# A decoder block's mixer: running sums of two sequences as 0/1 matmuls, plain-number biases, token-major inputs and a new order

## The diff under test

For sequences 2 and 3 (`BY_TOKEN = 2`) everything between the projections and the head mix lies with the tokens on partitions. Four scans of VectorE give way to four float32 matmuls with 0/1 matrices (`run_rows`, `ends_rows`, `past_rows`), each followed by a copy or two exponentials of ScalarE, and a transpose turns the result back. The rank's row offset, formerly the bias tile of the Relu, becomes a third matmul of every unit (`before` by `half`); that bias and those of the rounding and epsilon steps are plain numbers now. The square of the sign is a step of its own (`nonzeros`). x, ctx and the output are laid out by token in memory. A table of 384 KB more is loaded (`tok`). `ORDER` is replaced throughout.

```diff
+            def chunk_caps(self, g):
+                self.st.done(self.e.tensor_scalar(grow[:, c], grow[:, c], HOP_MAX, 1.0, ALU.min, ALU.max))
+                self.st.done(self.e.tensor_scalar(shed[:, c], shed[:, c], 1.0, 1.0 / HOP_MAX, ALU.min, ALU.max))
+                self.capped[g] = self.st.done(
+                    self.e.tensor_tensor(shed[:, c], shed[:, c], ecar[:, c], ALU.mult))
+            def settle(self, g):
+                self.st.done(self.e.tensor_tensor(settled[:, c], summed[:, c], ecar[:, c], ALU.mult))
+                self.e.tensor_tensor(seed_rows[:, c], settled[:, c], grow[:, c], ALU.mult)\
+                    .then_inc(m[g].sem("seeds_ready"), 1)
+            def carry_by_token(self, g):
+                self.st.done(self.e.tensor_tensor(carried[:, c], carried[:, c], shed[:, c], ALU.mult))
+                self.e.tensor_tensor(final_rows[:, c], settled[:, c], carried[:, c], ALU.add)\
+                    .then_inc(m[g].sem("seeds_ready"), 1)
...
-                for n in range(3):
-                    st.done(g_.memset(eps_sb[:, n:n + 1], EPS[n]))
...
-                st.done(a.activation(w, in_, ACT.Ln, bias=eps_sb[:, eps:eps + 1], scale=scale))
+                st.done(a.activation(w, in_, ACT.Ln, bias=EPS[eps], scale=scale))
...
+                if g == BY_TOKEN:
+                    a.activation(rise[:, c], cc[:, c], ACT.Exp).then_inc(m[g].sem("shrink_ready"), 1)
+                    a.activation(ecar[:, c], cc[:, c], ACT.Exp, scale=-1.0).then_inc(m[g].sem("ecar_ready"), 1)
...
+                if g == BY_TOKEN:
+                    a.activation(grow[:, c], wide(TURN_BANK[g], which), ACT.Exp)
+                    a.activation(shed[:, c], wide(TURN_BANK[g], which), ACT.Exp, scale=-1.0)\
+                        .then_inc(m[g].sem("fade_ready"), 1)
...
+            def scan_copy(g, n, out_):
+                a.wait_ge(*m[g].at("scan_made", n))
+                return copy(out_[:, cols(which)], wide(TURN_BANK[g], which))
...
-                a.wait_ge(q["signs_made"], 2 * u + 1)
-                a.activation(nonzeroT[:, n, :], signT[:, n, :], ACT.Square).then_inc(q["signs_made"], 1)
+
+            def nonzeros(u):
+                n = u % MARKS
+                a.wait_ge(q["signs_made"], u + 1)
+                a.activation(nonzeroT[:, n, :], signT[:, n, :], ACT.Square).then_inc(q["nonzeros_made"], 1)
...
-                a.activation(barredT[:, u % MARKS, :], ps_rank[:, RANK_AT], ACT.Relu, bias=rank_from)\
+                a.activation(barredT[:, u % MARKS, :], ps_rank[:, RANK_AT], ACT.Relu, bias=1.0 - TOPK)\
...
+            def sum_rows(g, rows, over, made, n=1):
+                t.wait_ge(*m[g].at(made, n))
+                mm(wide(TURN_BANK[g], which), rows, over[:, cols(which)]).then_inc(m[g].sem("scan_made"), 1)
+            def sum_dt(g):
+                sum_rows(g, run_rows, dt_, "dt_ready")
+            def sum_chunks(g):
+                sum_rows(g, ends_rows, cc, "cc_ready")
+            def sum_state(g):
+                sum_rows(g, run_rows, lifted, "vin_ready")
+            def sum_carry(g):
+                sum_rows(g, past_rows, seed_rows, "seeds_ready")
...
                 mm(ps_rank[:, RANK_AT], by_sign[:, :], signT[:, n, :], stop=False)
+                mm(ps_rank[:, RANK_AT].rearrange("p (j s) -> p j s", j=HG), before[:, :],
+                   half[:, :].unsqueeze(1).broadcast_to([P, HG, S]), start=False, stop=False)
...
-    per_core = {'x': arr('x').reshape(CORES, SB, S, D), 'ctx': arr('ctx_1024').reshape(CORES, SB, S, D)}
+    per_core = {'x': arr('x').reshape(CORES, SB, S, D).transpose(0, 2, 1, 3),
+                'ctx': arr('ctx_1024').reshape(CORES, SB, S, D).transpose(0, 2, 1, 3)}
```

More of the change, by code:

```diff
@@ L74 @@
 C_COS, C_SIN, C_HD, C_HM, C_BO = 0, 128, 256, 264, 280
-C_RANK = C_BO + D
-C_N = C_RANK + 1
+C_N = C_BO + D
+K_COS, K_SIN, K_DTB, K_RUN, K_ENDS, K_PAST = (D * j for j in range(6))
+K_N = 6 * D
 W_Q, W_K, W_OUT_T, W_OUT, W_V, W_O = (D * j for j in range(6))
@@ L95, in tables, with token_tables @@
     return c
+def token_tables(dt_bias):
+    half = DH // 2
+    inv = (1.0 / np.float32(10000.0) ** (np.arange(0, DH, 2, dtype=np.float32) / np.float32(DH))).astype(np.float32)
+    freqs = np.arange(S, dtype=np.float32)[:, None] * inv[None, :]
+    ch = np.arange(P)
+    sign = np.where(ch % DH < half, -1.0, 1.0).astype(np.float32)
+    source, token = np.arange(S)[:, None], np.arange(S)[None, :]
+    same, ends = source // CHUNK == token // CHUNK, source % CHUNK == CHUNK - 1
+    run = same & (source <= token)
+    upto = ends & (source >= CHUNK) & (source // CHUNK <= token // CHUNK)
+    past = ends & (source // CHUNK < token // CHUNK)
+    return np.concatenate([np.cos(freqs).astype(np.float32)[:, ch % half],
+                           np.sin(freqs).astype(np.float32)[:, ch % half] * sign[None, :],
+                           np.broadcast_to(dt_bias[None, :], (P, D)), run, upto, past], axis=1).astype(np.float32)
 def head_masks():
@@ L127 @@
[L127 to L166, removed]
@@ L172 @@
-    scores.29 weigh.23 bar_rest.23 rank.24 signs.24 top.109 top.103 top.105 ffn_out.0 times_v.23 turn_gaps.25 weigh.24
-    falls.25 out_mean.0 normalise.2 gaps.27 falls.26 top.106 highs.28 top.107 exps.23 barred.24 scores_copy.29
-    ctx_copy.2 signs.25 out_sum.0 barred.25 exps.24 inverse.2 falls.27 out_offset.0 gaps.28 falls.28 gaps.29
-    bar_rest.24 rank.25 idle.13 idle.14 turn_gaps.26 times_v.24 weigh.25 bar_rest.25 rank.26 on_turn.1 scores.30
-    signs.26 out_spread.0 barred.26 exps.25 out_rstd.0 signs.27 exps.26 scores_copy.30 barred.27 out.0 signs.28
@@ new lines @@
+    chunk_cum.0 warm.2 decays.0 x_turn.0 chunk_decay.0 idle.0 state.0 xT_copy.0 mk.0 chunk_exps.0 rms.1 bias.0 seed.0
+    gate_sigmoid.0 carry_cum.0 xs.1 carry.0 mk_copy.0 bias_copy.0 mix.0 v_attn_copy.0 squares.2 xs_turn.1 raw_start.0
+    gated.0 xn.1 project_out.0 first_raw.0 rms.2 clip_xn.1 mixer_sum.0 warm.3 warm.4 mixer_rstd.0 ctx_turn.1 conv.1
+    first_scores.0 mixer_offset.0 xs.2 x1.0 top.0 x1_turn.0 falls.0 x1T_copy.0 conv_exp.1 top.1 project_q.0 idle.1
+    conv_cap.1 q_first.0 top.2 conv_sigmoid.1 scores.1 xs_turn.2 silu.1 top.3 scores_copy.1 q_second.0 highs.1
@@ new lines @@
+    project_dt.1 gaps.0 lows.1 xn.2 project_values.1 top.4 ctxT_copy.1 scores.2 dt_exp.1 clip_xn.2 v_copy.1 top.5
+    turn_gaps.0 dt_cap.1 scores_copy.2 rope.1 top.6 signs.0 scores.3 softplus.1 q_third.0 conv.2 cum.1 scores_copy.3
+    q_fourth.0 cap_cum.1 vin.1 nonzeros.0 highs.2 decay.1 chunk_cum.1 scores.4 top.8 conv_exp.2 chunk_decay.1
+    project_kv.1 conv_cap.2 rank.0 top.12 scores_copy.4 weigh.0 decays.1 lows.2 top.9 idle.2 chunk_exps.1 barred.0
+    conv_sigmoid.2 scores.5 top.7 bar_rest.0 project_gate.1 state.1 scores_copy.5 seed.1 gaps.1 exps.0 carry_cum.1
@@ new lines @@
+    gate_exp.1 highs.4 k_copy_high.1 carry.1 lows.4 turn_gaps.1 top.16 scores.6 k_copy_low.1 gate_cap.1 mix.1 top.20
+    silu.2 mixer_residual.1 gate_sigmoid.1 top.10 mx_copy.1 project_dt.2 scores_copy.6 gated.1 signs.1 v_attn_copy.1
+    falls.1 top.13 project_out.1 nonzeros.1 rank.1 dt_exp.2 falls.2 top.14 times_v.0 mixer_sum.1 idle.3 mixer_mean.1
+    dt_cap.2 mixer_spread.1 scores.7 top.11 barred.1 idle.4 top.15 mixer_rstd.1 gaps.2 ctx_turn.2 top.17 scores_copy.7
+    weigh.1 softplus.2 mixer_offset.1 gaps.3 x1.1 bar_rest.1 highs.6 turn_gaps.2 exps.1 quantise_w1.0 x1_turn.1 top.24
@@ new lines @@
+    sum_dt.2 signs.2 x1T_copy.1 top.28 nonzeros.2 project_q.1 cum_copy.2 weigh.2 top.18 q_first.1 rank.2 q_second.1
+    lows.6 barred.2 top.29 q_third.1 bar_rest.2 turn_gaps.3 q_fourth.1 top.21 scores.8 ctxT_copy.2 project_values.2
+    falls.3 top.22 scores_copy.8 project_kv.2 signs.3 falls.4 v_copy.2 top.25 cap_cum.2 exps.2 sum_chunks.2 rope.2
+    nonzeros.3 top.19 scores.9 k_copy_low.2 top.26 weigh.3 times_v.1 scores_copy.9 top.23 times_v.2 v_attn_copy.2
+    decays.2 highs.8 rank.3 lows.8 gaps.4 project_gate.2 top.32 barred.3 scores.10 gaps.5 chunk_exps.2 turn_gaps.4
@@ new lines @@
+    top.27 vin.2 scores_copy.10 top.30 signs.4 scores.11 gate_exp.2 bar_rest.3 nonzeros.4 rank.4 top.31 exps.3 gaps.6
+    top.36 scores_copy.11 weigh.4 barred.4 k_copy_high.2 chunk_caps.2 idle.5 highs.10 turn_gaps.5 top.40 bar_rest.4
+    sum_state.2 signs.5 times_v.3 top.44 nonzeros.5 scores.12 state_copy.2 falls.5 rank.5 top.33 exps.4 project_vT.0
+    scores_copy.12 settle.2 weigh.5 barred.5 top.34 vT_copy.0 bar_rest.5 turn_gaps.6 idle.6 top.37 falls.6 sum_carry.2
+    top.45 signs.6 scores.13 gaps.7 nonzeros.6 rank.6 top.38 carry_copy.2 gate_cap.2 carry.2 barred.6 top.41
@@ new lines @@
+    gate_sigmoid.2 turn_gaps.7 times_v.4 top.35 signs.7 top.39 scores_copy.13 gaps.8 turn_final.2 nonzeros.7 rank.7
+    highs.12 exps.5 lows.10 lows.12 mixer_residual.2 final_copy.2 top.48 barred.7 scores.14 turn_gaps.8 top.52 weigh.6
+    signs.8 gaps.9 mix.2 scores_copy.14 top.42 rank.8 nonzeros.8 falls.7 mx_copy.2 bar_rest.6 top.46 times_v.5 gated.2
```

(159 more changed lines are left out.)

157 lines of the change are left out of this document (72 added, 85 removed).

## What the kernel has to compute

```python
# x, ctx: 32 sequences x 128 tokens x 128 channels, float32; 16 heads of 8
def mixer(x):                                    # chunks of 32 tokens
    xc = silu(causal_depthwise_conv(rmsnorm(x), K=4) + conv_b)
    dt_raw, v, gate_raw = split(xc @ in_proj_w, 3)
    dt = clip(softplus(dt_raw + dt_bias), 0.001, 2.0); gate = sigmoid(gate_raw)
    v_in = rope(v) * dt
    L = clip(cumsum_in_chunk(-dt), -20, 0);  L_st = L - max(L)
    chunk_out = exp(L_st) * cumsum_in_chunk(exp(-L_st) * v_in)
    cum_decay = clip(cumsum_over_chunks(L[last]), -80, 0)
    ncd = clip(cum_decay - max(cum_decay), -20, 0)
    carries = cumsum(shift(chunk_out[last] * exp(-ncd))) * exp(ncd)
    final = chunk_out + carries * exp(L)
    return x + (head_mix(final) * gate) @ out_proj_w
def xattn(x, ctx):                               # 16 heads, 128 queries x 128 keys
    s = q @ k.T / sqrt(8)
    s = s where it is among the 32 largest of its row, else -inf
    return softmax(s) @ v @ Wo + bo
x = layernorm(x + mixer(x)); x = layernorm(x + xattn(x, ctx))
x = layernorm(x + ffn(x))                        # 512 hidden, quantised to 8 bits
```

## Baseline

| | before |
|---|---|
| median of 3 runs (all cores, slowest) | 129.99 us (129.19 to 130.34) |
| span of the profiled execution | 128.1 us (cores 126.8 to 128.1 us) |
| TensorE matmul busy | 112.5 us (88%) |
| VectorE busy | 112.1 us (88%) |
| ScalarE busy | 106.4 us (83%) |
| GpSimd busy | 83.6 us (65%) |
| mean granted TensorE clock, core 0 to 7 | 0.988 to 1.000 of full speed |

### One profiled run, no edit

One profiled execution on the slowest core, in us unless ns is written; L12 is line 12 of the kernel. 1 busy time (PEld: TensorE's weight loads), 2 busy tenths in 40 slices (PEclk: granted clock), 3 DMA queues, 4 the chain that ended last, 5 costly groups with the idle time before them and its releaser, 6 DMA issues.

```text
span 128.1 us, 3290 instructions; the slowest of 8 cores (126.8 to 128.1 us)
## 1 busy us (share of the span) xinstructions
PE 112.5 (88%) x772; PEld 86.3 (67%) x772; DVE 112.1 (88%) x728; ACT 106.4 (83%) x350; POOL 83.6 (65%) x191
## 2 busy tenths in 40 slices
PE   6776899987998989898999999999989999999960
PEld 4454467854765678767868588777777977887640
DVE  5437579799999999979999999999999999998543
ACT  4365968999889999978997898999889999899532
POOL 6823655588998899987988767377647666651010
PEclk9999999999999999999999999999999999999998
DMA  3783000000000000000000000000000000100001
GB/s 65 171 261 123 2 10 3 0 0 0 0 0 3 5 0 0 3 0 3 0 5 3 0 3 5 0 3 0 3 0 5 0 0 3 44 5 0 0 0 41
DMA packets 3068, 2.45 MB, mean 19 GB/s; under 512 B 229, under 2 KB 2794, under 8 KB 3050
## 3 DMA queue, kind: packets, MB, share of 16 engines
q1 hardware_dynamic: 2906, 2.18, 6.2%
...
## 4 chain that ended last, share of the span: by engine, by line
PE 35%; POOL 17%; ACT 17%; issue 11%; DVE 11%; DMA 6%; SPq 2%; POOLq 0%; ACTq 0%; DVEq 0%
PE ps_scores L1559 7%; PE ps_ctx L1559 6%; DMA x_sb<-in_x 6%; PE ps_probsT L1559 5%; POOL gap L813 5%; PE ps_rank L1796 4%; PE ps_rank L1559 3%; PE ps_b L1559 3%; DVE top L913 3%; ACT barredT L1407 3%; DVE split L933 3%; ACT signT L1398 2%; POOL fall L823 2%; ACT sc_sb L1147 2%; PE ps_d L1559 2%
## 5 line engine op out<-in xcount | busy, mean ns | idle before, releaser
L913 DVE MAX8 top<-split 128x8 f32<-128x128 f32 (+1 forms) x180 | 37.2, 257 | 0.8 <-DVE split L933 0.8
L933 DVE MATCH_REPLACE8 split<-top,split 128x64 f32<-128x64 f32 (+1 forms) x120 | 28.2, 242 | 0.0
L813 POOL TENSOR_TENSOR gap<-sc_sb,top 128x256 f32<-128x256 f32 x31 | 19.7, 638 | 9.1 <-DVE top L913 7.5
L1559 PE MATMUL ps_scores<-kmaskT,qT 128*128 128x256 f32 x62 | 20.3, 409 | 1.6 <-ACT sc_sb L1147 0.8
L823 POOL TENSOR_TENSOR fall<-sc_sb,top 128x256 f32<-128x256 f32 x31 | 18.9, 616 | 3.3 <-PE ps_probsT L1559 2.9
L1559 PE MATMUL ps_probsT<-ident_sb,fall 128*128 128x128 f32 x124 | 19.8, 282 | 0.9 <-POOL fall L823 0.5
L1559 PEld LDWEIGHTS ps_probsT<-ident_sb,fall 128*128 128x128 f32 x124 | 16.7, 191 | 2.2 <-issue 1.0
L1559 PEld LDWEIGHTS ps_ctx<-vaug,prT 128*128 128x128 f32 x120 | 15.5, 191 | 0.7 <-ACT prT L1424 0.5
L1407 ACT ACTIVATE barredT<-ps_rank,cst 128x256 bf16<-128x256 f32 x31 | 14.6, 470 | 1.3 <-PE ps_rank L1559 1.1
L1559 PE MATMUL ps_ctx<-vaug,prT 128*128 128x9 f32 x120 | 15.5, 246 | 0.0
L1796 PE MATMUL ps_rank<-ident_sb,gap 128*128 128x128 f32 x62 | 12.6, 285 | 2.7 <-ACT barredT L1407 1.6
...
## 6 DMA issues: line engine op xcount, KB each, us to landing
...
```

The source lines that it names most:

```text
L813: g_.tensor_tensor(gap[:, u % MARKS, :, :], sc_sb[:, s, :, :], top[:, s, :, TOPK - 1:TOPK].broadcast_to([P, HG, S]), ALU.subtract)\
L913: ins = v.max(top[:, s, j, 8 * r:8 * r + 8], left(j))
L933: ins = v.match_replace(after(j), top[:, s, j, 8 * r:8 * r + 8], left(j), TAKEN)
L1559: return t.matmul(out_, lhsT, rhs, start=start, stop=stop)
```

## A guess before measuring

The prediction took VectorE, working almost without a gap from about 20 us, as the bound. It summed 129.99 - 2.2 (scans shed) - 0.8 (start and separate square) = 127.0 us, with a range of 124.8 to 129.6 us.

## On the chip

Run time went up by 2.7%.

| | before | after |
|---|---|---|
| median of 5 runs | 129.99 us (129.19 to 130.56) | 133.8 us (132.24 to 133.93) |
| ratio after to before | | 1.027, 95% interval 1.022 to 1.032: slower |
| span of the profiled execution | 128.1 us | 132.0 us |
| VectorE busy, core 0 | 112.16 us | 110.52 us |
| first top round starts, core 0 | 16.9 us | 18.06 us |

The ratio is one of means and leaves out one of the five executions after the change, in which one die was over 1% longer than the other at a lower clock.

What follows compares the result with a forecast made beforehand.

Steps and rivals of the forecast that it cites:

- the new order and the loads by token take some tenths off the start: Before the first top round: by-token loads and new order save some tenths; with the separate square of the sign, 0.8 us.
- what VectorE sheds comes out of the time as long as the others can follow: Middle of the kernel: VectorE, nearly gapless from about 20 us, sheds scans of the last mixer group, about 2.2 us.
- The Relu with the bias tile: ScalarE, 31 units: Relu without the bias tile drops from 470 towards 387 ns, 2.6 us back, so ScalarE stays level.
- The rank's matmuls: TensorE: 31 more matmuls, most falling where it waits for the square of the sign; nothing counted on the path.
- The overload of TensorE: 31 matmuls at about 0.11 us and 3 us float32 land in 95% busy stretches: about 132 us; slower had chance 0.09.

## Afterwards

### Why the prediction was wrong

**The main cause of the slowdown is TensorE's clock, and the prediction had no term for it.** The new order leaves TensorE busy only 0.88 of the 2 us from 28 us on, and on one or more cores it is then granted 1.2 GHz instead of 2.4 for up to 7 us. The sum of the prediction went from the engines' work and waits alone and left the clock as it was. The profiled slowest core spans 132.0 us, where most cores have 129. With 13 matmuls of constants put into that stretch and nothing else changed, no core fell and the kernel took 131.22 us instead of 133.8 us: 2.6 of the 3.8 us. Cores that kept their clock span the same 128.9 us (median) with and without these matmuls. The other way round, the kernel before with 20 matmuls of constants left out had the clock fall on all eight cores at 28 to 31 us, though it cost only 0.8 us there (130.92 against 130.15 us).

The Trainium skill, in "TensorE: Matmul & The Clock Gate", section "Part 1: The HAM clock gate", says that the throttled clock is the default and that activity releases it. The levels and the direction agree with this trace: 0.50 granted behind the 2 us in which TensorE was busy for 0.88, and 1.00 again behind a stretch in which it was busy for 4.00 of 4 us.

**That the new order and the loads by token take some tenths off the start: this step failed.** The start cost 1.1 us. The first turn (transpose) of ctx now stands behind 17 matmuls of constants and runs at 8.71 us instead of 4.86 us on core 0. So ScalarE can't copy the masked keys before the first `dt` as it did at 8.25 us; four such copies now fall between `dt_` and the decays, whose first exponential moves from 11.69 to 12.74 us. With the old order of the start (and the filled stretch) the kernel took 129.96 us, and the first top round came 1.04 us sooner. Of the gain that was counted on, that kernel has 0.2 us: its first top round starts at 16.7 us, against 16.9 us before the change (medians of the cores).

**That what VectorE sheds comes out of the time as long as the others can follow: the condition did not hold.** The scans went as counted, 2.2 us of durations (1.09, 0.67 and two small ones). Start to start they had held VectorE for 1.9 us, since the next instruction begins before the recorded end of one. But from the first to the last top round it took 98.5 us after and 98.6 us before on core 0. In between VectorE's busy time fell by only 1.3 us (one scan that stayed, the carries of the second sequence, took 0.57 us instead of 0.17 us), and its idle time grew by 1.2 us (2.3 to 3.5 us). What it waited for in that stretch (total, times, longest), first before the change and then after it:

```profile
DVE top L913 <- DVE split L933: 0.8, 3, 0.3
DVE high L948 <- ACT sc_sb L1147: 0.7, 1, 0.7
DVE carr L1019 <- POOL seeds L602: 0.5, 1, 0.5
```

```profile
DVE high L1014 <- ACT sc_sb L1215: 1.1, 3, 0.5
DVE top L983 <- POOL split L907: 0.7, 1, 0.7
DVE carr L1085 <- POOL seeds L638: 0.7, 1, 0.7
DVE top L983 <- DVE split L999: 0.3, 1, 0.3
```

After the change these are waits for score copies, for the lower halves and for a seed of the second sequence. The first two belong to the new order as well as to the added load of ScalarE and TensorE, and no run parts the two. That idle time took the place of work is shown by the trace; which part of the new order makes it stays open. It isn't that the matmuls by token were a bad trade. With the scans given back in the same order, cores that kept their clock spanned 129.9 us against 128.9 us (medians), so the matmuls were worth about 1.0 us. That kernel took 133.81 us against 131.22 us, and the rest of the difference comes with falls of the clock.

**The end had no term either, and it grew by 0.5 us.** From the last top round to the end it is 11.8 us before (median of the cores) and 12.3 us after, with the filled stretch and the old start too. The chain of waits now runs through one group of four matmuls of constants more, on core 0 at 120.81 us. Before, such a group ran at 116.17 us, while the chain ran through ScalarE and GpSimd:

```profile
120.81 0.44 PE ps_ctx L1667 x4
```

No run took that group out, so this cause is read from the trace and not tested.

**The terms that held.** The Relu with the bias tile went from 470 to 383 ns (87 ns for each of 31). The rank's matmuls lie off the path: alone, with the plain biases, they gave 130.1 us against 130.15 us of the kernel before. The Trainium skill, in "ScalarE: Activation LUTs", section "What ACT_TABLE_LOAD costs", puts each per-partition pointer operand at about 93 ns over an immediate; the trace's 87 ns agrees. The overload of TensorE, named as the way to the slower side at about 132 us, gave nearly the right time for a wrong reason, which is luck: TensorE did not have too much to do but too little for a moment. Its price was loose too, as 31 matmuls at 0.11 us and 3 us of float32 work are 6.4 us and not 4 to 5.

So the way back is 133.8 us, 131.22 us with the stretch filled, and 129.96 us with the old start as well, where the kernel before takes 129.89 us on that chip. It doesn't come lower: the first to the last top round takes as long as before, and the end 0.5 us longer, so most cores span 127.6 us against 127.4 us.
